# A one-layer vision tower: a filler product, a scale, a reduction and a load are moved or taken out

## What was changed

Four things: one of the two ones products around the third tile's norm row is gone; the last tile multiplies by the reciprocal of its largest deviation (with the floor in an extra column of dev) and by 127, computes the quantum afterwards, and is rounded in one VectorE evacuation of both halves instead of one half on ScalarE and one on VectorE; the row sums of the output weights come behind the first softmax subtraction, and GpSimd's clearing of res and what follows waits for the last normalised rows; the token rows are issued once the second third of w_proj has landed, not the first. With it the last turn goes ahead of the second int8 product on TensorE, and the order of ScalarE and VectorE at the end is changed to suit.

```diff
@@ dev, bank order
-    dev = sb("dev", [P, TILES, D])
+    dev = sb("dev", [P, TILES, D + 1])
-                + [("wo", 2), ("qt", 0), ("fs", 0), ("qt", 1), ("ff", 0), ("ff", 1), ("qt", 2), ("ff", 2)])
+                + [("wo", 2), ("qt", 0), ("fs", 0), ("qt", 1), ("ff", 0), ("qt", 2), ("ff", 1), ("ff", 2)])
-    HALVES = (("ot", BLOCKS - 1), ("qt", TILES - 1))
+    HALVES = (("ot", BLOCKS - 1),)
@@ sync
-            sp.wait_ge(s_wproj[0], 16)
+            sp.wait_ge(s_wproj[1], 16)
             sp.dma_start(tokr[:].rearrange("p a d -> p (a d)"), token_rows).then_inc(s_tokr, 16)
@@ gpsimd
             root(3, 2)
+            pool.wait_ge(s_hn, TILES)
             pool.memset(res[:], 0.0).then_inc(s_clear, 1)
@@ scalar
             square_sum(2)
+            fsb_evac()
             qt_evac(1)
-            fsb_evac()
             deviation_and_mean(0)
-            qt_evac(2)
             deviation_and_mean(1)
@@ tensor
             def ff(t):
                 k_bank = bank("ff", t, 0)
-                pe.wait_ge(s_qt, t + 1)
+                if t == TILES - 1:
+                    pe.wait_ge(s_qt_last, 1)
+                else:
+                    pe.wait_ge(s_qt, t + 1)
...
             proj(2, 1, range(KC - 1, KC))
-            ones_products(1, SCORE + 1)
             norm_rows(2)
             ones_products(1, SCORE + 1)
             centre(2)
@@ vector
             def largest(t):
                 r = ROWS[t]
                 dve.wait_ge(s_dev, t + 1)
-                scale_at[t] = mark(dve.tensor_reduce(zscale[0:r, t, 0:1], dev[0:r, t, :], AX.X, ALU.max,
+                used = D
+                if t == TILES - 1:
+                    dve.wait_ge(s_floor, 1)
+                    used = D + 1
+                scale_at[t] = mark(dve.tensor_reduce(zscale[0:r, t, 0:1], dev[0:r, t, 0:used], AX.X, ALU.max,
                                                      apply_absolute_value=True))
...
-            def last_turned_half():
+            def last_inverse():
+                t, r = TILES - 1, ROWS[TILES - 1]
+                settle(scale_at[t])
+                scale_at[t] = mark(dve.reciprocal(zscale[0:r, t, 2:3], zscale[0:r, t, 0:1]))
+
+            def last_quotients():
+                t, r = TILES - 1, ROWS[TILES - 1]
+                settle(scale_at[t])
+                dve.tensor_scalar(zr[0:r, t, :], dev[0:r, t, 0:D], zscale[0:r, t, 2:3], INT8_MAX, ALU.mult,
+                                  ALU.mult).then_inc(s_zr, 1)
+
+            def last_quantum():
+                t, r = TILES - 1, ROWS[TILES - 1]
+                dve.tensor_scalar(zscale[0:r, t, 1:2], zscale[0:r, t, 0:1], 1.0 / INT8_MAX, None,
+                                  ALU.mult).then_inc(s_quantum, 1)
+
+            def last_rounded():
                 t = TILES - 1
-                dve.wait_ge(s_qt_mm, t + 2)
-                dve.tensor_scalar(qT[:, t, 1, 0:ROWS[t]], ps[:, bank_of["qt", t, 1], P:P + ROWS[t]], -ROUND, None,
-                                  ALU.add).then_inc(s_qt_half, 1)
+                dve.wait_ge(s_qt_mm, t + 1)
+                dve.tensor_scalar(qT[:, t, :, 0:ROWS[t]],
+                                  ps[:, bank_of["qt", t, 0], 0:DC * P].rearrange("p (c n) -> p c n", c=DC)
+                                  [:, :, 0:ROWS[t]], ROUND, -ROUND, ALU.add, ALU.add).then_inc(s_qt_last, 1)
...
+            dve.memset(dev[:, TILES - 1, D:], DEVIATION_FLOOR).then_inc(s_floor, 1)
...
             norm3(2)
-            weight_sums()
             row_max(0)
             shifted(0)
+            weight_sums()
...
             row_mean_of(2)
-            quantum(2)
-            inverse(2)
-            quantise(2)
+            last_inverse()
+            last_quotients()
+            last_quantum()
             feed_forward(0)
+            last_rounded()
             feed_forward(1)
-            last_turned_half()
             feed_forward(2)
             finish(2)
```

More of the change, by code:

```diff
@@ L172, in build_program @@
     s_root = {n: sem(f"s_root{n}") for n in (2, 3)}
+    s_floor = sem("s_floor")
     s_quantum, s_row_scale, s_devm = sem("s_quantum"), sem("s_row_scale"), sem("s_devm")
-    s_qt_half = sem("s_qt_half")
+    s_qt_last = sem("s_qt_last")
     s_fs_mm, s_fsb = sem("s_fs_mm"), sem("s_fsb")
@@ L455, in qt_evac @@
                     act.wait_ge(s_clear, 6)
[L456 to L459, removed]
                 act.activation(qT[:, t, :, 0:ROWS[t]],
@@ L502, in square_sum @@
                     act.wait_ge(s_var[4], t)
-                act.activation(squares[0:r, :], dev[0:r, t, :], ACT.Square,
+                act.activation(squares[0:r, :], dev[0:r, t, 0:D], ACT.Square,
                                accum_out=sumsq[0:r, t:t + 1]).then_inc(s_var[4], 1)
@@ L510, in deviation_and_mean @@
                 act.wait_ge(s_dev, t + 1)
-                act.activation(devm[0:r, t, :], dev[0:r, t, :], ACT.Identity,
+                act.activation(devm[0:r, t, :], dev[0:r, t, 0:D], ACT.Identity,
                                bias=row_mean[0:r, t:t + 1]).then_inc(s_devm, 1)
@@ L578, in drained @@
                     pe.wait_ge(s_mean, i + 1)
-                elif kind == "qt" and part == 1:
-                    pe.wait_ge(s_qt_half, 1)
+                elif kind == "qt" and i == TILES - 1:
+                    pe.wait_ge(s_qt_last, 1)
                 elif kind == "qt":
@@ L775, in qt @@
             def qt(t):
+                k_bank = bank("qt", t, 0)
+                pe.wait_ge(s_zr, t + 1)
                 for c in range(DC):
[L777 to L780, removed]
                     mm = pe.transpose(ps[:, k_bank, c * P:c * P + ROWS[t]], zr[0:ROWS[t], t, c * P:(c + 1) * P],
                                       ident[0:ROWS[t], 0:ROWS[t]])
-                    if c == 1 or ("qt", t) in HALVES:
-                        mm.then_inc(s_qt_mm, 1)
+                mm.then_inc(s_qt_mm, 1)
             def ff(t):
                 k_bank = bank("ff", t, 0)
-                pe.wait_ge(s_qt, t + 1)
+                if t == TILES - 1:
+                    pe.wait_ge(s_qt_last, 1)
+                else:
+                    pe.wait_ge(s_qt, t + 1)
                 if t == 0:
@@ L791, in ff @@
                 for c in range(DC):
-                    if c == 1 and ("qt", t) in HALVES:
-                        pe.wait_ge(s_qt_half, 1)
                     mm = pe.matmul(ps[0:ROWS[t], k_bank, 0:D], qT[:, t, c, 0:ROWS[t]], fq[:, c, :],
@@ L969, in deviation @@
                 dve.wait_ge(s_hb, t + 1)
-                dve.tensor_tensor(dev[0:r, t, :], ps[0:r, bank_of["wo", t, 0], 0:D], hb[0:r, t, :],
+                dve.tensor_tensor(dev[0:r, t, 0:D], ps[0:r, bank_of["wo", t, 0], 0:D], hb[0:r, t, :],
                                   ALU.add).then_inc(s_dev, 1)
@@ L993, in quantise @@
                 settle(scale_at[t])
-                dve.tensor_scalar(zr[0:r, t, :], dev[0:r, t, :], zscale[0:r, t, 2:3], ROUND, ALU.mult,
+                dve.tensor_scalar(zr[0:r, t, :], dev[0:r, t, 0:D], zscale[0:r, t, 2:3], ROUND, ALU.mult,
                                   ALU.add).then_inc(s_zr, 1)
-            def last_turned_half():
+            def last_inverse():
[12 more added lines that the diff above has]
+            def last_rounded():
                 t = TILES - 1
-                dve.wait_ge(s_qt_mm, t + 2)
-                dve.tensor_scalar(qT[:, t, 1, 0:ROWS[t]], ps[:, bank_of["qt", t, 1], P:P + ROWS[t]], -ROUND, None,
-                                  ALU.add).then_inc(s_qt_half, 1)
+                dve.wait_ge(s_qt_mm, t + 1)
+                dve.tensor_scalar(qT[:, t, :, 0:ROWS[t]],
+                                  ps[:, bank_of["qt", t, 0], 0:DC * P].rearrange("p (c n) -> p c n", c=DC)
+                                  [:, :, 0:ROWS[t]], ROUND, -ROUND, ALU.add, ALU.add).then_inc(s_qt_last, 1)
             def feed_forward(t):
@@ L1016, in finish @@
                 dve.wait_ge(s_mean, t + 1)
-                dve.scalar_tensor_tensor(res[0:r, t, :], fo[0:r, t, :], row_mean[0:r, t:t + 1], dev[0:r, t, :],
+                dve.scalar_tensor_tensor(res[0:r, t, :], fo[0:r, t, :], row_mean[0:r, t:t + 1], dev[0:r, t, 0:D],
                                          ALU.add, ALU.add).then_inc(s_last, 1)
```

## What the kernel has to compute

```python
patches = ...                                  # 36 patches of 768 values per image
z = _layernorm(patches, ln1_g, ln1_b)
z = einsum('bnp,pe->bne', z, W_proj) + b_proj  # 768 -> 256
z = _layernorm(z, ln2_g, ln2_b)
h = concatenate([cls, z], axis=1) + pos_emb    # 37 tokens of 256
# attention: 16 heads of 16, causal, linear distance decay
h = h + attn(_layernorm(h)) 
# int8 product with one scale a row and one a column
n = _layernorm(h)
lhs_scale = maximum(max(abs(n), axis=2), 1e-12) / 127
q_lhs = clip(round(n / lhs_scale), -127, 127)
out = h + (q_lhs @ q_rhs) * lhs_scale * rhs_scale
```

## Where the time went without the edit

| | |
|---|---|
| median of 3 runs | 56.35 us (56.32 to 56.57) |
| profiled execution: its own time | 56.69 us |
| profiled execution: span of the slowest core | 55.1 us |
| TensorE matmul busy | 46.5 us (84%) |
| TensorE weight load busy | 36.8 us (67%) |
| VectorE busy | 32.0 us (58%) |
| GpSimd busy | 31.4 us (57%) |
| ScalarE busy | 25.0 us (45%) |
| chain that ended last | TensorE 60%, DMA 14%, VectorE 8%, issue 6% |
| TensorE idle before the projection (L619) | 1.6 us, for w_proj |

### Its profile

The page is one execution under the profiler, slowest core; times in us unless marked ns, Lnnn a source line. Parts: engine busy times, 40 slices in busy tenths (PEclk is TensorE's granted clock), DMA queues, the critical chain, the costliest instruction groups (busy, mean ns, idle before and its releaser), DMA issues.

```text
span 55.1 us, 1760 instructions; the slowest of 8 cores (54.2 to 55.1 us)
## 1 busy us (share of the span) xinstructions
PE 46.5 (84%) x550; PEld 36.8 (67%) x550; DVE 32.0 (58%) x96; ACT 25.0 (45%) x70; POOL 31.4 (57%) x62
## 2 busy tenths in 40 slices
PE   0999983699999999999796999999999999976300
PEld 0999840476856775988595799798899694833100
DVE  1006470179679947777892593393854189779420
ACT  0440000035010004298949979267479964697100
POOL 3990009894845270432669877888887015267800
PEclk9999999999999999999999999999999999999995
DMA  0399689999950000000000000000000000000052
GB/s 0 66 309 138 132 247 279 235 339 406 240 192 0 6 12 0 0 0 0 0 0 6 12 6 0 12 0 0 0 12 0 0 0 0 0 6 12 0 150 76
DMA packets 2059, 3.99 MB, mean 72 GB/s; under 512 B 241, under 2 KB 914, under 8 KB 2050
## 3 DMA queue, kind: packets, MB, share of 16 engines
q1 hardware_dynamic: 1904, 3.78, 25.0%
q10 hardware_dynamic: 146, 0.10, 0.7%
HBM read 3.56 MB, written 0.31 MB: 70 GB/s over the span
## 4 chain that ended last, share of the span: by engine, by line
PE 60%; DMA 14%; DVE 8%; issue 6%; ACT 2%; SPq 2%; POOL 1%; DVEq 0%; ACTq 0%; POOLq 0%
DMA wraw<-w_proj 14%; PE ps L619 12%; PE ps L732 6%; PE ps L747 6%; PE ps L771 6%; PE ps L699 6%; PE ps L688 5%; PE ps L654 3%; PE ps L636 3%; PE ps L720 2%; PE ps L760 2%; PE ps L713 2%; DVE st L862 2%; PE ps L794 2%; SPq L239 2%
## 5 line engine op out<-in xcount | busy, mean ns | idle before, releaser
L619 PE MATMUL ps<-wraw,xg 128*111 128x256 f32 (+1 forms) x36 | 9.1, 388 | 1.6 <-DMA wraw<-w_proj 1.6
L619 PEld LDWEIGHTS ps<-wraw,xg 128*111 128x111 f32 (+1 forms) x36 | 5.7, 172 | 4.1 <-issue 3.1
L326 POOL TENSOR_TENSOR rstd<-above,powers 111x1 f32<-111x1 f32 (+1 forms) x9 | 5.1, 568 | 5.1 <-DVE above L877 4.6
L408 ACT ACTIVATE musig_t<-ps 3x111 f32<-3x111 f32 (+1 forms) x3 | 0.7, 247 | 14.9 <-PE ps L645 14.9
L688 PE MATMUL ps<-hT,wa 128*128 128x111 f32 (+1 forms) x48 | 6.2, 277 | 0.1
L627 PE MATMUL ps<-ones 128*128 128x128 f32 x22 | 5.1, 405 | 1.4 <-POOL ones L347 1.4
L688 PEld LDWEIGHTS ps<-hT,wa 128*128 128x128 f32 x48 | 5.7, 191 | 0.6 <-issue 0.6
L314 POOL TENSOR_TENSOR musig<-above,powers 111x2 f32<-111x2 f32 (+1 forms) x3 | 2.3, 759 | 6.4 <-DVE eps L887 6.4
L627 PEld LDWEIGHTS ps<-ones 128*128 128x128 f32 x22 | 4.6, 305 | 1.6 <-issue 1.6
L424 ACT ACTIVATE KK<-ps,bkm,consts_sb 128x111 f32<-128x111 f32 (+1 forms) x12 | 4.2, 433 | 1.8 <-PE ps L688 1.8
L927 DVE TENSOR_REDUCE mx<-ps 101x16 f32<-101x592 f32 x4 | 3.1, 771 | 2.3 <-PE ps L720 2.2
(11 more groups left out here) (106 smaller groups left out, 94.1 us busy)
## 6 DMA issues: line engine op xcount, KB each, us to landing
wraw<-w_proj SPq DMA_DIRECT2D x3, 256.0 KB, 5.6
wa<-w_attn SPq DMA_DIRECT2D x1, 768.0 KB, 8.3
xc<-x_cols SPq DMA_DIRECT2D x2, 333.0 KB, 7.4
tokr<-token_rows SPq DMA_DIRECT2D x1, 336.0 KB, 6.4
wa<-w_attn SPq DMA_DIRECT2D x1, 256.0 KB, 9.0
ft<-ffn_t SPq DMA_DIRECT2D x1, 256.0 KB, 8.6
out<-res SPq DMA_DIRECT2D x2, 112.0 KB, 1.9
xc<-x_cols SPq DMA_DIRECT2D x1, 222.0 KB, 3.2
```

Source lines behind the costliest of these rows:

```text
L326: ins = pool.tensor_tensor(rstd[n][0:r, t:t + 1], above[n][0:r, t:t + 1], powers[0:r, 1:2], ALU.pow)
L619: mm = pe.matmul(ps[0:PROJ_COLS[t], bank_of["proj", t, 0], 0:D], xg[t][:, k, :], wraw[:, k, :], start=(k == 0), stop=(t == 0 and k == KC - 1))
```

## A guess before measuring

The prediction took one chain in the program all cores share as the bound, TensorE for 60% of the span. Its terms, 0.35 + 0.1 + 0.05 = 0.5 us off 56.35, gave 55.85 us, range 55.3 to 56.35.

## Measured

Slower: a run takes 2.9% more time than it did.

The changed kernel took 58.8 us (57.87 to 61.93, 4 runs) against 56.46 us (56.32 to 56.63) of the kernel before beside it; the ratio is 1.029, interval 1.020 to 1.037: slower.

A forecast was written before the change was run, and what follows sets the result against it.

The forecast's parts named there:

- Taking out a ones product at the third norm, and holding the clearing of res behind the last normalised rows: Third norm and last normalised rows: TensorE's chain starts 0.15 to 0.22 us earlier, and 0.16 us bounds the second gain.
- What is won stays won: From the third turn to 47.9 us the chain is TensorE alone, so about 0.35 us won earlier is kept.
- The end, with the scale off the last tile's chain: Last tile: reciprocal instead of quantum saves 0.26 us; against the one VectorE rounding, 0.1 us is kept.
- The rounding of both halves: Kernel end: one VectorE rounding replaces two engines' halves, about 0.4 us for both, after both turns.
- Issuing the token rows later: Load queue: the last third of w_proj may land earlier, 0 to 0.2 us won, 0.05 as likeliest.
- The strongest way to the other side: Loads behind the token rows land later; third tile's columns keep TensorE waiting 1.1 us: 56.95 us; slower overall 0.09.
- The sum: Whole kernel: 0.35 + 0.1 + 0.05 = 0.5 us off 56.35; faster by over 0.5% 0.70.

## Review

### Why the prediction was wrong

It forecast 55.85 us, 0.5 us won, with 9% for slower; the change lost about 1.6 us in the ratio (1.029). The main cause is two parts of the change together, one of which the prediction never priced. The first is the new one-column clearing of dev to the floor at the head of VectorE's list: with it VectorE stands 0.36 us before the third tile's patch moments and 0.25 us before the last deviation, with no wait shown. The second is the late issue of the token rows. With the clearing moved to GpSimd the change measured 0.998 of the time before, with the token rows issued early 1.002, with both 0.989; with the late token rows as the only change, 1.006. Medians over all executions give the same order: 1.041 for the change, then 1.001, 1.003 and 0.986. Where both parts are in, TensorE waits 0.6 to 0.7 us before the first turn (the transposes of the first tile's normalised rows) on six of eight cores, besides 0.3 to 1.7 us at the second norm row on five, and on some cores its clock then falls: 0.72 or 0.73 from 22 to 28 us on three of eight, an estimated 1.7 us of work each. The slowest core sets the time.

Point by point:

- *Taking out a ones product at the third norm, and holding the clearing of res behind the last normalised rows, bring 0.35 us (0.15 to 0.22 us and 0.16 us).* Right in mechanism and near in size. With the rows issued early and the clearing on GpSimd, the first turn to the third took 7.50 us, before 7.93 us (means of eight cores): 0.43 us. With only the product put back into the changed kernel it was 7.74 us, so each is worth about 0.2 us. The normalised rows took 0.41 us for 0.77. What it did not see is that the product also kept TensorE busy: with it put back, and all else as changed, no core's clock fell and the ratio was 1.015 instead of 1.029.
- *What is won stays won, since from the third turn to 47.9 us the chain is TensorE alone.* This step failed. The added clearing shifted VectorE's list by an instruction, and a gap before the last deviation made the second deviation to the third 2.18 us for 1.85: 0.33 us on every core, three quarters of the 0.43 us won. With the clearing moved it is 1.85 us again.
- *The end, with the scale off the last tile's chain, brings 0.1 us.* Right: 4.08 us for 4.18 from the start of the last deviation to that of the last result. The rounding of both halves, estimated at 0.4 us, took 0.39 us.
- *Issuing the token rows later brings 0 to 0.2 us, since they stand behind w_proj in the queue.* This step failed in its sign. TensorE did get on sooner. With the clearing on GpSimd it was busy 5.67 us of the stretch from 6 to 12 us with late token rows and 5.11 us with early ones (means of eight cores), but 9.24 us against 9.92 us from 12 to 22 us. It won 0.56 us and ran into GpSimd's and VectorE's lists for 0.68 us. The slowest core's first turn starts 0.33 us later with the late rows (19.25 for 18.92 us).
- *The strongest way to the other side is that the third tile's columns, which are loaded behind the token rows, keep TensorE waiting for 1.1 us: 56.95 us.* The loads were the right place and the columns the wrong load: no TensorE wait for them decided anything. The token rows themselves, which GpSimd meets in its list ahead of the second norm row and the first root, landed as late as 14.2 us, and the time went past the price given.
- *The sum.* It had no term for the added clearing, though it stands in the diff. Without that and without the late load, the parts give 0.43 us to the third turn, 0.13 us from there to the first deviation (16.62 to 16.49 us, unforeseen, its cause not tested) and 0.10 us at the end: 0.66 us. The measured ratio of 0.989 is 0.62 us off 56.19 us. That these agree so closely is partly luck, as in the profiled executions the first turn also starts 0.35 us earlier on the mean core (18.96 to 18.60 us), which none of the parts explains.

What VectorE's gaps are can be read further from the trace. Its records of VectorE hold semaphore waits too, which the timeline leaves out. Counted with them, the first gap lies between the 59th and the 60th record: in the changed kernel the 59th is a semaphore wait and the 60th the third tile's first patch moments, which start 0.47 to 0.48 us after it. Without the added clearing those moments are the 59th record, and the 60th, a semaphore wait, comes 0.44 to 0.45 us after their start, while they are still running (0.57 us). In the kernels with the clearing that same wait comes 0.04 us after their start, so it is not what it waits for that holds it. The first pause is thus there in all eight kernels, at the same place in the list; the added instruction moved it from behind a running instruction to in front of one that could have started. The second gap lies 128 records on, between the 187th and the 188th record: 0.43 us from a semaphore wait to the last deviation, against 0.10 us between the same two without the clearing. There the 188th record is a wait for that deviation's own result, behind which a pause would not show. Why the list pauses there stays open, and the clearing was not tried alone in the kernel before.

### What to carry to other kernels

Price every instruction that a diff adds to a list, also one of a column at the head where the engine is idle: it shifts everything behind it, here across two places where the list pauses. After a change look for new idle that the profile puts down to nothing. A load that lets the bottleneck run ahead wins only what the other lists can follow: find the next list that the bottleneck meets, and whose wait stands ahead of that work. A filler product that looks like lost time may be what keeps the clock up behind an idle stretch, so take it out last, once the idle is gone.

### What the hardware showed that was not expected

- One more VectorE instruction near the start, a one-column clearing of 0.06 us, brought 0.36 us of idle some 15 us later and 0.25 us some 45 us later, the same on all eight cores and in every profiled kernel that had it (four), and in none of the four that had not. The pause behind the first, 0.44 to 0.48 us between VectorE's 59th and 60th record, is in all eight kernels; without the added instruction a running one hides it. An 8 KB packet of an instruction queue starts 0.6 to 0.7 us behind the end of the first gap on 26 of the 32 cores that have it, later on the other six. The Trainium skill, Advanced Engine Details and Errata, ISA Cache, says that an engine holds its instructions in two lines of 256; the two gaps here lie 128 records apart, and no run shows whether they are the loading of instructions.
- On the changed kernel TensorE's clock fell to a mean of 0.72 over six microseconds, between its levels of 1.2 and 2.4 GHz, on three cores that had idled 1.3 to 2.4 us between 12 and 22 us; cores that had idled 0.3 to 1.1 us kept it. It is no sharp line: with the floor on GpSimd a core lost it that had idled 1.1 us, and with the ones product put back one kept it that had idled 1.4 us. The Trainium skill, TensorE: Matmul & The Clock Gate, What's actually happening, has the clock set by how busy the array has been; the trace agrees in so far as the three cores that lost it are the three that had idled most. Eight key products took 1.82 us on core 5 and 1.11 us on core 6.
- GpSimd's list was late on some cores for a second reason. On core 6 of the changed kernel a cast met VectorE's scaling of the second tile, because that tile's columns had landed earlier; on core 0 it did not. Timelines of core 6 and core 0:

```profile
9.58 1.00 DVE L886 TENSOR_TENSOR xg<-xc,consts_sb 128x666 f32<-128x666 f32 x1 [1.29 <-DMA xc<-x_cols]
...
9.82 0.91 POOL L360 CAST identb<-consts_sb 128x128 bf16<-128x128 f32 x1
```

```profile
9.65 0.29 POOL L360 CAST identb<-consts_sb 128x128 bf16<-128x128 f32 x1
```

It took 0.91 us for 0.29, on cores 1, 4 and 6: the three on which TensorE waited for the second norm row although GpSimd had not waited for the token rows. In the kernel before it took 0.29 us on all eight. The Trainium skill, SBUF — State Buffer, Who interferes with whom, says that some VectorE instructions and GpSimd's lock a shared pair of ports, and that whichever comes first blocks the other; the trace agrees, as it does in the normalised rows beside the clearing of res, 0.77 us for 0.41.
